# A maxima tile of two heads and half of the keys, instead of one head and all keys

### What does this kernel compute?

```python
b, n, c = x.shape                                   # 1, 1024, 128
scale = (c // H) ** (-0.5)                          # H = 16 heads of 8 channels
qkv = (x @ qkv_w + qkv_b).reshape(b, n, 3, H, D)
q, k, v = jnp.moveaxis(qkv, 2, 0)
attn = jnp.einsum('bnhd,bmhd->bhnm', q, k) * scale
attn = jax.nn.softmax(attn, axis=-1)                # subtracts each row's maximum
out = jnp.einsum('bhnm,bmhd->bnhd', attn, v).reshape(b, n, c)
```

### What was edited?

A maxima tile now holds two heads (2 and 3, or 0 and 1, alternating) and one half of the keys. Its two matmuls lie on two different groups of 32 partitions, those that the score matmuls next to it in the program do not use. The reduction writes two maxima per row and key half; one VectorE minimum for each unit joins the two key halves, after the first reduction of the next unit, and GpSimd waits for it. The first unit's tiles take the first half of the keys first, so VectorE and GpSimd swap two of the builds, and the masked keys of the first unit are made in eight halves instead of four wholes.

```diff
     half, g = divmod(u, NG)
-    return u, g, i % GH, half, i // GH
+    return u, g, 1 - i % 2, half, i // 2 % HB, i // (2 * HB)
...
-        return (1, g, r) if r < 2 else (0, g, 0)
+        return ((1, g, 0), (0, g, 0), (1, g, 1))[r]
...
-                pool.wait_ge(vec_free, max_job(UT * (u + 1) - 1) + 1)
+                pool.wait_ge(max_joined, u + 1)
...
-                if t < GH:
-                    nc.scalar.activation(k_head[:, t, :], k_st[:, 0, :].bitcast(f32), ACT.Copy, scale=head_rows[:, t:t + 1]).then_inc(k_head_set, 1)
+                if t < 2 * GH:
+                    kh, hh = t // GH, (2, 3, 0, 1)[t % GH]
+                    if t == GH:
+                        sc.wait_ge(built_p, 1)
+                    nc.scalar.activation(k_head[:, hh, halves[kh]], k_st[:, 0, halves[kh]].bitcast(f32), ACT.Copy,
+                                         scale=head_rows[:, hh:hh + 1]).then_inc(k_head_set, 1)
...
                 for n in range(2):
+                    hh = 2 * p + n
                     if GH <= t < UT:
-                        last = mm(slot[:, halves[n]], q_st[:, g, at:at + P], k_head[:, hh, halves[n]], start=True, stop=True)
+                        last = mm(slot[:, halves[n]], q_st[:, g, at:at + P], k_head[:, hh, halves[kh]], start=True, stop=True)
                     else:
-                        last = mm(slot[:, halves[n]], q_st[rows, g, at:at + P], k_st[rows, g, halves[n]], start=True, stop=True)
+                        rows = slice(ROWS * hh, ROWS * (hh + 1))
+                        last = mm(slot[:, halves[n]], q_st[rows, g, at:at + P], k_st[rows, g, halves[kh]], start=True, stop=True)
...
-            part_stack(2)
+            part_stack(1)
 
             def row_max(t):
-                u, i = divmod(t, UT)
+                u, _, p, _, b, kh = max_tile_of(t)
                 assert jobs[0] == max_job(t)
                 slot = vec_slot()
-                V.tensor_reduce(neg_max[:, u, i:i + 1], slot, axis=AX.X, op=ALU.max, negate=True).then_inc(vec_free, 1)
+                V.tensor_reduce(neg_max[:, u, kh, b, 2 * p:2 * (p + 1)], slot.rearrange("p (h k) -> p h k", h=2), axis=AX.X, op=ALU.max,
+                                negate=True).then_inc(vec_free, 1)
+                if t and t % UT == 0:
+                    join_max(u - 1)
+                if t == MAX_TILES - 1:
+                    join_max(u)
+
+            def join_max(u):
+
+                ve.wait_ge(vec_free, max_job(UT * (u + 1) - 1) + 1)
+                V.tensor_tensor(neg_max[:, u, 0, :, :], neg_max[:, u, 0, :, :], neg_max[:, u, 1, :, :], ALU.min).then_inc(max_joined, 1)
```

More of the change, by code:

```diff
@@ L91, in build_of @@
         g, r = divmod(b, 3)
-        return (1, g, r) if r < 2 else (0, g, 0)
+        return ((1, g, 0), (0, g, 0), (1, g, 1))[r]
     return 0, b - 3 * NG, 1
 def builds_by_pool(b):
-    return b if b < 2 else b - 1
+    return b - 1
 PROLOGUE = {0: ("build", 3), 2: ("build", 4), 4: ("build", 5), 6: ("values", 0), 8: ("context", 0), 9: ("values", 1),
@@ L258, in build @@
         ident_r = sb("ident_r", [P, P], f32r, att)
-        neg_max = sb("neg_max", [P, UNITS, UT], f32, att)
+        neg_max = sb("neg_max", [P, UNITS, 2, HB, GH], f32, att)
         halves = (slice(0, HALF), slice(HALF, N))
@@ L354, in build @@
         m_made = sem("m_made")
+        max_joined = sem("max_joined")
         score_ready = sem("score_ready")
@@ L450, in part_stack @@
                 pool.wait_ge(score_done, build_tile(b) + 1)
-                if b == 1:
+                if b == 2:
                     pool.wait_ge(rows_marked, 1)
@@ L467, in split_max @@
             def split_max(u):
-                pool.wait_ge(vec_free, max_job(UT * (u + 1) - 1) + 1)
+                pool.wait_ge(max_joined, u + 1)
                 if u:
                     pool.wait_ge(score_ready, turned_maxima_tile(u - 1) + 1)
-                whole = neg_max[:, u, :].rearrange("p (b h) -> p b h", h=GH)
+                whole = neg_max[:, u, 0, :, :]
                 parts = m_pad[:, :, :].rearrange("p b (h w) -> p b h w", w=VW)
@@ L500, in split_rows @@
                 low.then_inc(rows_low, 1)
-            part_stack(1)
+            part_stack(2)
             for b in (3, 4, 5):
@@ L574, in take_build @@
                 if b >= FULLS:
-                    if b - FULLS in (0, 2):
-                        sc.wait_ge(built_v, (b - FULLS) // 2 + 1)
+                    if b - FULLS < 2:
+                        sc.wait_ge(built_v, b - FULLS + 1)
                     else:
@@ L610, in _ @@
             sc.wait_ge(built_v, 1)
-            sc.wait_ge(built_p, 1)
             for t in range(UT + LEAD):
@@ L780, in max_tile @@
             def max_tile(t):
-                u, g, hh, half, b = max_tile_of(t)
+                u, g, p, half, b, kh = max_tile_of(t)
                 if t == 0:
                     pe.wait_ge(built_v, 2)
-                if t % UT == 0:
-                    pe.wait_ge(built_p, 1 if u == 0 else builds_by_pool(3 * u + 2 if u < NG else 2 * NG + u))
-                rows = slice(ROWS * hh, ROWS * (hh + 1))
+                if t == UT // 2:
+                    pe.wait_ge(built_p, 1)
+                if t and t % UT == 0:
+                    pe.wait_ge(built_p, builds_by_pool(3 * u + 2 if u < NG else 2 * NG + u))
                 at = HALF * half + P * b
@@ L790, in max_tile @@
                 if GH <= t < UT:
-                    pe.wait_ge(k_head_set, min(t, 2 * GH - 1) - GH + 1)
+                    pe.wait_ge(k_head_set, GH * kh + (4 if p == 0 else 2))
                 for n in range(2):
+                    hh = 2 * p + n
                     if GH <= t < UT:
-                        last = mm(slot[:, halves[n]], q_st[:, g, at:at + P], k_head[:, hh, halves[n]], start=True, stop=True)
+                        last = mm(slot[:, halves[n]], q_st[:, g, at:at + P], k_head[:, hh, halves[kh]], start=True, stop=True)
                     else:
-                        last = mm(slot[:, halves[n]], q_st[rows, g, at:at + P], k_st[rows, g, halves[n]], start=True, stop=True)
+                        rows = slice(ROWS * hh, ROWS * (hh + 1))
+                        last = mm(slot[:, halves[n]], q_st[rows, g, at:at + P], k_st[rows, g, halves[kh]], start=True, stop=True)
                 last.then_inc(vec_ready, 1)
```

### What did one profiled run look like?

One profiled execution on the slowest core, in us unless ns is written; L12 is line 12 of the kernel. 1 busy time (PEld: TensorE's weight loads), 2 busy tenths in 40 slices (PEclk: granted clock), 3 DMA queues, 4 the chain that ended last, 5 costly groups with the idle time before them and its releaser, 6 DMA issues.

```text
span 474.6 us, 7822 instructions
## 1 busy us (share of the span) xinstructions
PE 455.8 (96%) x2915; PEld 290.2 (61%) x2915; DVE 361.8 (76%) x617; ACT 316.3 (67%) x567; POOL 155.3 (33%) x168
## 2 busy tenths in 40 slices
PE   8899999999999999999999999999989999999992
PEld 6454444444444444443587788777767768888882
DVE  4898777878878888834488977779979857768756
ACT  3537878877787778788966888877877763242230
POOL 5555024710754526300143444443433440000000
PEclk9999999999999999999999999999999999999998
DMA  8200000000000000000330020000000000000000
GB/s 278 76 1 0 3 2 1 1 0 1 2 1 0 1 1 1 2 0 2 90 90 1 0 90 1 2 0 0 2 1 1 0 0 1 3 0 1 23 1 22
DMA packets 6862, 8.37 MB, mean 18 GB/s; under 512 B 1572, under 2 KB 5160, under 8 KB 6824
## 3 DMA queue, kind: packets, MB, share of 16 engines
q1 hardware_dynamic: 6264, 7.61, 5.1%
q10 hardware_dynamic: 560, 0.26, 0.2%
HBM read 7.35 MB, written 0.52 MB: 17 GB/s over the span
## 4 chain that ended last, share of the span: by engine, by line
PE 77%; DVE 15%; ACT 4%; issue 3%; POOL 0%; POOLq 0%; DVEq 0%; ACTq 0%
PE psum L841 14%; PE psum L827 11%; PE psum L796 8%; PE psum L1024 6%; DVE hid L1287 3%; PE psum L922 3%; PE psum L1009 3%; PE psum L1011 3%; PE psum L1010 3%; DVE neg_max L1103 3%; PE psum L923 3%; PE psum L935 3%; PE psum L924 3%; PE psum L937 3%; PE psum L936 3%
## 5 line engine op out<-in xcount | busy, mean ns | idle before, releaser
L1103 DVE TENSOR_REDUCE neg_max<-psum 128x1 f32<-128x1024 f32 x128 | 155.2, 1224 | 32.8 <-PE psum L796 32.3
L632 ACT ACTIVATE probs<-psum 128x512 f32<-128x512 f32 x256 | 138.2, 597 | 36.5 <-PE psum L827 34.1
L549 POOL TENSOR_TENSOR hid_lo<-hid,hid_hi 128x512 fp32r<-128x512 f32 (+1 forms) x51 | 66.4, 1302 | 117.6 <-ACT hid_hi L646 117.6
L1287 DVE TENSOR_TENSOR hid<-gelu,psum 128x512 f32<-128x512 f32 (+1 forms) x102 | 69.3, 685 | 29.4 <-ACT gelu L662 25.0
L841 PE MATMUL psum<-probs,v_strip 128*32 128x256 f32 x1024 | 81.6, 391 | 1.2 <-ACT probs L632 0.7
L796 PE MATMUL psum<-k_st,q_st 32*128 32x512 f32 x232 | 77.7, 418 | 1.3 <-DVE q_st L1093 1.3
L646 ACT CAST hid_hi<-hid 128x512 fp32r<-128x512 f32 (+1 forms) x102 | 62.8, 616 | 17.2 <-DVE hid L1287 16.2
L662 ACT ACTIVATE gelu<-psum 128x512 f32<-128x512 f32 (+1 forms) x102 | 61.0, 598 | 18.1 <-PE psum L924 17.8
L827 PE MATMUL psum<-q_st,k_st 32*128 32x512 f32 x256 | 64.7, 495 | 0.2 <-ACT full L580 0.2
L827 PEld LDWEIGHTS psum<-q_st,k_st 32*128 32x128 f32 x256 | 24.0, 181 | 51.4 <-ACT probs L632 44.3
L683 ACT ACTIVATE silu<-psum 128x512 f32<-128x512 f32 x32 | 19.0, 598 | 48.1 <-PE psum L1011 48.0
(11 more groups left out here) (162 smaller groups left out, 671.3 us busy)
## 6 DMA issues: line engine op xcount, KB each, us to landing
ctx_rows<-in_ctx SPq DMA_DIRECT2D x5, 640.0 KB, 9.1
w_rows<-in_L_ffn_w_weight SPq DMA_DIRECT2D x1, 1024.0 KB, 5.9
x_rows<-in_x SPq DMA_DIRECT2D x2, 256.0 KB, 4.1
out<-x_rows SPq DMA_DIRECT2D x2, 256.0 KB, 2.3
wqkv<-in_L_attn_qkv_w ACTq DMA_DIRECT2D x1, 192.0 KB, 3.6
bias_v<-in_L_attn_qkv_b ACTq DMA_DIRECT2D x1, 64.0 KB, 6.9
wproj<-in_L_attn_proj_w SPq DMA_DIRECT2D x1, 64.0 KB, 9.9
bias_p<-in_L_attn_proj_b SPq DMA_DIRECT2D x1, 64.0 KB, 10.4
```

The source lines that it names most:

```text
L549: nc.gpsimd.tensor_tensor(hid_lo[0:rows, k % 4, :], hid[0:rows, k % 3, :], hid_hi[0:rows, k % 4, :].bitcast(f32), ALU.subtract).then_inc(x ...
L632: nc.scalar.activation(probs[:, n % 2, hh, :], bank, ACT.Exp, scale=SCALE).then_inc(score_done, 1)
L1103: V.tensor_reduce(neg_max[:, u, i:i + 1], slot, axis=AX.X, op=ALU.max, negate=True).then_inc(vec_free, 1)
L1287: V.tensor_tensor(hid[0:rows, k % 3, :], gelu[0:rows, k % 2, :], cross_bank(k)[0:rows, :], ALU.mult).then_inc(xa_hid, 1)
```

### How long did it take before?

| what | before |
| --- | --- |
| median of 3 runs | 477.85 us |
| the profiled execution | 476.35 us |
| its span in the trace | 474.6 us |
| granted TensorE clock, mean | 0.997 |
| TensorE matmul busy, share of the span | 455.8 us, 96% |
| VectorE busy | 361.8 us, 76% |
| ScalarE busy | 316.3 us, 67% |
| GpSimd busy | 155.3 us, 33% |
| last chain, share of TensorE | 77% |
| the row-maximum reductions, 128 of them | 155.2 us |
| first and last score matmul start at | 37.9 us, 228.3 us |

### What was predicted before the run?

TensorE was taken to bound the attention stage, with VectorE the limit after the change. Terms of 12.4 + 3 - 2 gave about 13.4 us off: 464.5 us, between 459 and 470 us.

### Did it help?

Change in run time: -5.3%.

The changed kernel takes 452.1 us (median of 4 executions, 451.91 to 452.5) against 477.1 us before (476.2 to 479.14): a ratio of 0.9471, 95% interval 0.9437 to 0.9506.

What follows compares the result with a forecast made beforehand.

Steps and rivals of the forecast that it cites:

- TensorE alone bounds the attention stage: Attention stage: the chain runs on TensorE alone, with half steps of 1.46 or 1.23 us.
- Long half steps are those whose maxima head is also a score head; making all of them short takes 12.4 us off: Half of the 108 tiles beside scores are long; disjoint heads make every half step 1.23 us, 54 x 0.23 = 12.4 us off.
- Both matmuls of the tile may hide, TensorE would need 1.0 us: Half steps beside scores: a tile's two matmuls, now disjoint from each other, may both hide; TensorE then needs only 1.0 us.
- That will hardly pay further, since VectorE needs 1.23 us per half step: Half steps: hiding both maxima matmuls adds little, as a 1.225 us reduction keeps VectorE at 1.23 us; 3 us in the sum.
- VectorE as the limit of the changed kernel: Half steps after the change: VectorE becomes the limit at 1.23 us each, whatever TensorE does; ScalarE is nearly as full.
- The eight minima and the late join cost 2 us: VectorE: eight small added minima cost some 2 us in all; the join comes one reduction (1.23 us) later.
- The prologue stays: Prologue, ahead of the scores: bounded by reductions already, so it should keep its time.
- The way to a slower kernel: Reductions with two results per row cost 0.25 us more: half steps 1.48 us, prologue plus 5 us, near 484 us; slower 0.04.

### Why the gain was twice the predicted one

The main cause: in the score steps TensorE set the pace, and it pays for passes of 512 columns (0.23 us each, shared by matmuls on different groups of 32 partitions), not for matmuls; the change cuts the passes of a half step, which is two score matmuls, one maxima tile and the weighted sums. A maxima tile cost two such passes of 0.23 us in half of the half steps and one in the others; with two heads in a tile, both other than those of the scores beside it, it costs none. Of the 37 us that this is worth by the count (108 half steps x 1.5 x 0.23), 22.3 us came off between the first score and the last maxima matmul. The evidence: that stretch took 165.6 us before, 155.1 us with the head order changed alone (467.6 us in all against 478.05 us), 153.3 us with two-headed tiles whose heads are those of the scores beside them (462.5 us, with the swapped builds), and 143.3 us with both (452.1 us); and where, in the changed kernel, the two followers ScalarE and VectorE had only half of the elements of their exponentials and reductions to work on, the maxima matmuls' share of the chain was 0.01 to 0.06 us in the half steps shown and the stretch 130.1 us, close to the 128.3 us counted.

Point by point:

- "TensorE alone bounds the attention stage": right. With reductions of half the length the kernel before took 478.1 us, the same as unaltered. ScalarE was not made cheaper there; from the first score to the last maxima matmul its part of the chain was 2.2%.
- "Long half steps are those whose maxima head is also a score head; making all of them short takes 12.4 us off": right in kind and nearly in size. The reordered heads alone took 10.5 us off.
- "Both matmuls of the tile may hide, TensorE would need 1.0 us": right for TensorE, as the kernel with cheaper exponentials and reductions shows (0.57 + 0.43 + 0.01 us).
- "That will hardly pay further, since VectorE needs 1.23 us per half step": **this is the step that failed.** The term for it, 3 us, measured 22.3 - 12.4 = 9.9 us. The 1.23 us were set against the bare half steps of 1.23 and 1.46 us. But 54 steps took 165.6 us, 1.53 us a half step, since builds (1.05 us), context transposes (0.6 us) and the turning of maxima also run on TensorE between them. VectorE waited 28.7 us in all: some 20 us of it in pieces of 0.49 to 1.29 us, about as long as those jobs, and the rest in pieces of 0.23 to 0.32 us. A faster half step can win there although VectorE's own work stays as it was; the wait fell to 13.8 us. The prediction quoted those 28.7 us and then let only 3 of them count. The mean over the stretch, not the bare half step, was the number to hold VectorE's cost against. And the cost was too high as well: reductions without a break start 1.13 us apart in the changed kernel with halved exponentials, 1.14 us in the prologue of the kernel before. How much of the miss goes to either error was not separated.
- VectorE as the limit of the changed kernel: wrong too. Reductions of half the length won only 1.6 us. Exponentials of half the length won 9.2 us (442.9 us): ScalarE holds the changed kernel back first, with a score that waits for its bank in every second half step, and VectorE comes next: with the exponentials halved already, halved reductions won 4.6 us more. The prediction called ScalarE nearly as full and charged nothing for it.
- "The eight minima and the late join cost 2 us": wrong, they cost next to nothing. A join takes 0.17 us on an engine that does not set the pace, and the turn of a later unit found its maxima ready (the split of one ended at 122.67 us in the trace, its turn began at 122.91 us). Only the first unit's turn, ahead of the scores, waited 0.72 us for GpSimd.
- "The prologue stays": nearly. It got shorter by about 1.3 us, measured from the first build's copy to the first score (28.4 to 27.1 us), in that the first maximum is reduced 4.35 us after that copy instead of 5.36. VectorE now makes the first two builds it needs without a break, and GpSimd's build is needed only after eight tiles.
- The way to a slower kernel, a dearer reduction with two results: it takes 1.220 us against 1.225 us. (The 484 us named for that case do not follow from its terms either: 1.48 us against a mean bare half step of 1.345 us is 14.6 us over 108 half steps, and with 5 us more ahead of the scores that is near 497 us.)

In the sum, the traces' 24.4 us exceed the predicted 13.4 us by 11.0 us: 6.9 us from the failed step, 2 us from minima and join that cost nothing, 2.45 us ahead of the scores, less 0.4 us behind the maxima tiles. Of the 2.45 us, 1.2 us are luck: the first build started earlier in that execution, and nothing in the change accounts for it.

### What carries over to other kernels?

Count passes, not matmuls: for operands on 32 partitions, write down the program's order and begin a new pass wherever a matmul needs a group of partitions that is in use; two heads of half the keys instead of one head of all keys cost the reader nothing here (1.220 us a tile against 1.225 us), and they need one pass where one head needs two. When the bounding engine gets faster, hold the next engine's cost against the mean time of the stretch, odd jobs included, and count the wait of each follower (here 28.7 and 29.8 us) as what can be won at most. Then look for the second follower: of two engines with nearly equal load, making one cheaper alone can win almost nothing (1.6 us) and making the other cheaper more than five times that (9.2 us).

### What did the runs show of the hardware?

Passes of 32 partitions, by themselves. Ahead of the scores, the first maxima tile of the kernel before (one head, one group of partitions) and of the changed kernel (two heads, two groups), each a line of the timeline (start, length, engine, line, what):

```profile
14.18 0.70 PE L796 MATMUL psum<-k_st,q_st 32*128 32x512 f32 x2 [1.29 <-DVE q_st L1093]
...
19.04 0.73 PE L794 MATMUL psum<-k_head,q_st 128*128 128x512 f32 x2 [0.41 <-DVE neg_max L1103]
```

```profile
12.13 0.50 PE L803 MATMUL psum<-k_st,q_st 32*128 32x512 f32 x2 [0.47 <-DVE q_st L1100]
```

Two matmuls of one group take 0.70 us, of two groups 0.50 us; and two full matmuls on 128 partitions take 0.73 us, like those on 32. The Trainium skill, "TensorE: Matmul & The Clock Gate", section "Why this matters for your kernels", has the same: "K=32 single mm = same time as K=128; gain is tile concurrency".

TensorE's clock in the prologue. In the kernel before, 13 executions fell into two groups: mean granted clock 0.993 or more and 475.9 to 476.5 us, or 0.984 to 0.990 and 477.8 to 478.9 us (4 and 9 of 13). The trace of the kernel before with shorter reductions has the second kind (stretch, busy time of PE, PEld, DVE, ACT and POOL with instructions, granted clock, DMA share, GB/s):

```profile
12.00:14.00 2.00, 0.71 (x4) 0.31 (x3) 1.26 (x1) 0.00 (x0) 0.71 (x1) 1.00 1.01 392
14.00:16.00 2.00, 2.00 (x7) 0.87 (x6) 1.41 (x2) 0.77 (x2) 0.00 (x0) 0.97 0.44 58
16.00:18.00 2.00, 2.00 (x3) 0.50 (x2) 2.00 (x2) 1.99 (x2) 1.83 (x2) 0.50 0.00 0
...
20.00:22.00 2.00, 2.00 (x5) 0.87 (x4) 1.75 (x2) 1.04 (x2) 1.19 (x1) 0.50 0.00 0
22.00:24.00 2.00, 2.00 (x12) 1.78 (x11) 1.02 (x1) 0.69 (x1) 0.77 (x2) 0.82 0.00 0
```

TensorE was busy for 0.71 of the 2 us from 12 to 14 us, and from 16 to 22 us it ran at 0.50, its lower level of 1.2 GHz. From the first build's copy to the first score this trace takes 31.0 us, against 28.4 us in the profiled execution of the kernel before, which kept its clock. The hole by itself does not settle it: that execution was busy for 0.89 us of the same 2 us and kept its clock, and with the reordered heads TensorE was busy for 0.93 us and fell to 0.50. The changed kernel, whose maxima begin earlier, has no such hole:

```profile
12.00:14.00 2.00, 1.87 (x8) 0.75 (x8) 1.23 (x1) 0.19 (x1) 1.11 (x1) 1.00 1.01 381
14.00:16.00 2.00, 1.94 (x8) 0.61 (x6) 1.84 (x2) 2.00 (x4) 1.25 (x2) 1.00 0.35 36
16.00:18.00 2.00, 1.43 (x5) 0.86 (x6) 2.00 (x3) 1.51 (x3) 1.82 (x3) 1.00 0.00 0
```

Its four executions had a mean clock of 0.994 to 0.995 and lay within 0.6 us. So about 1 us of the 25.0 us between the medians of 477.1 and 452.1 us, and about 2 us of the gain of the two-headed tile alone against 478.05 us, may be a clock that no longer falls; none of the 24.4 us between the two traces is. That the swap of the builds does this was not tried by itself.
